# Two unread products of 512 columns behind the recurrence's last TensorE product, and one of 256 columns ahead of the router's feature products

## The chip, the cores and the metric

The kernel runs as one program on the 8 cores of one Trainium2 chip. Each core takes half of the 1024 positions of one of four sequences (512 positions, the "own" half) and keeps all intermediate results to itself; no core waits for another. Each core has five engines with instruction streams of their own: TensorE (PE, matrix products; its weight loads are listed as PEld), VectorE (DVE), ScalarE (ACT), GpSimd (POOL) and SyncE (SP, which here issues nearly all of the DMAs). They wait for each other by semaphores.

The metric is device microseconds of the slowest core, as the median of the runs. About 0.3% (1.5 us here) is what a measurement of this kernel can tell from no change.

## The reference, cut to what matters

The whole is a two-layer decoder: attention by a delta rule with a router, cross-attention, a ternary feed-forward layer, attention over a bank, a second cross-attention and a routed spline layer, each followed by `x = _layernorm(x + ...)`. The change lies in the first of these, between the end of its recurrence and its router:

```python
def step(S, inp):                                    # the recurrence, 32 rows at a time
    qi, ki, ui, wi = inp
    attn = jnp.where(mask_incl, jnp.einsum('bhid,bhjd->bhij', qi, ki), 0.0)
    u_i = ui - jnp.einsum('bhik,bhkd->bhid', wi, S)
    o_i = jnp.einsum('bhik,bhkd->bhid', qi, S) + jnp.einsum('bhij,bhjd->bhid', attn, u_i)
    S = S + jnp.einsum('bhci,bhcd->bhid', ki, u_i)
    return (S, o_i)
...
outs = [local_out, mid_out, delta_out, v_direct]     # four branches, (B, L, 4 heads, 64)
feats = []
for o_ in outs:
    feats.append(o_.mean(-1)); feats.append(jnp.var(o_, -1, ddof=1))
for i in range(4):
    for j in range(i + 1, 4):
        feats.append((outs[i] * outs[j]).mean(-1))
router_feat = jnp.concatenate([hidden_states] + feats, axis=-1)   # 256 + 56 features
h1 = jax.nn.silu(router_feat @ r_w1 + r_b1)                       # 624 hidden units
logits = (h1 @ r_w2 + r_b2).reshape(B, L, H, 4)
p = jax.nn.softmax(logits, -1)
p = p * (1.0 - 4.0 * FLOOR) + FLOOR
mixed = sum((p[..., i:i + 1] * outs[i] for i in range(4)))        # then two RMS norms
return o_n.reshape(B, L, H * dh) @ Wo
```

The rest is the same before and after.

## The kernel before, in words

All numbers are 32-bit floats here. TensorE carries out each such product of 128-row operands as two passes, so one `pe.matmul` in the code stands as two MATMULs in the trace. Activations are kept twice: by rows of 128 positions (`xa`, four tiles of 128 x 256) and turned (`xT`, two tiles of 128 features x 512 positions). `PS` is the PSUM, eight banks of 512 columns. `ident` is a 128 x 128 identity.

The program is written by hand as a row of blocks. In a block each engine has its own code; the order is the order of writing, and waits on semaphores stand in the code. At a block's end all five engines meet: an engine starts the next block only when all have come to the end of this one. (In the trace this wait is put down to PE's sequencer at the line of the block, "PEq L651" and "PEq L1387".) The two blocks that matter:

**The recurrence's block** (line 651). Its last TensorE work is, for the four own tiles, `less_wS`, `state` and `outputs` (lines 788 to 809), with the part of the router's first layer that reads `xT` put between them: `router_x(m_)` (lines 823 to 826) multiplies one of five groups of hidden units (125, 125, 125, 125, 124 of the 624) with the 256 hidden features and leaves the sums open in PSUM banks 4, 2, 3, 0 and 1 (`R1_BANKS`). The last two, `router_x(3)` and `router_x(4)`, end PE's part. DVE goes on with the sums of the last tile's features (lines 1288 and 1326 to 1330) and ends the block.

**The router's block** (line 1387, in `route`). In PE's order of writing:

1. four transposes of the features `F` into bank 7 (line 1413), two transposes of the context rows (line 1418);
2. the feature products (line 1423): five products of the turned features `fT`, 56 rows x 512 columns, onto the open sums, each released by ACT's copy of `fT` and each followed by one ACT `Silu` (line 1509);
3. one product that adds up the absolute values of the feed-forward weights (line 1426), which waits for two DVE sums (lines 1557, 1558) and on which DVE's scalings (lines 1560 to 1571) wait;
4. the logits (line 1433): 20 products of 16 columns, in two halves, each half released to DVE's softmax;
5. the rows of the relative bias (lines 1439, 1440), which ACT copies to `browsb` (lines 1519, 1520);
6. the joins of the four branches (line 1448): 32 products of 128 x 128 with `ident`, eight for each tile, as DVE weighs them (line 1592);
7. norms (lines 1457 and 1467), the output product (line 1474), the keys of the next stage (line 1495).

DVE ends the block with a layer norm (line 259), ACT with the ternary weights (line 1537). SP issues 32 loads at the block's start, in the order of the lists; the last is `bv` (2 MB). Then it waits for ACT's copy of the bias rows, stores them to DRAM (`biasrow`, line 1400), waits for that store to land, and issues 16 loads that read it back with a shift per row (`bias`, line 1407). Behind the last of them SP comes to the block's end. The next block (line 2479) starts on PE with the transposes of line 301.

Of the kernel before, what the change touches and what calls it, by code (L numbers as in the profile page):

```python
# [27 lines left out]
D = 256  # L28
# [44 lines left out]
BLK = 16  # L73
QD = 32
OWN_TAPS = 16
BROW = MEM - 1 + G


# [43 lines left out]
def decoder(nc, A, out):  # L122
    ctx = ExitStack()
    with ctx:
        def sb(name, shape, dt=F32, c=ctx):
            return c.enter_context(nc.sbuf_tensor(name, shape, dt))
# [8 lines left out]
        PS = ctx.enter_context(nc.psum_tensor("PS", [P, 8, 512], F32))  # L135
        biasrow = nc.dram_tensor("biasrow", (XH, BROW), F32).ap()
        counts = {}


        ident = sb("ident", [P, P])  # L140
# [7 lines left out]
        xT = sb("xT", [P, ND, G])  # L148
# [164 lines left out]
        def delta_attention(sems):  # L313
# [3 lines left out]
            with st:  # L317
# [20 lines left out]
                def tap_of(k):  # L338
                    if k < OWN_TAPS:
                        return T_own[:, :, :].rearrange("p t n -> p (t n)")[:, k * P:(k + 1) * P]  # L340
                    b, i = divmod(k - OWN_TAPS, 4)
                    return O4[:, b, i // 2, i % 2 * P:(i % 2 + 1) * P]
# [308 lines left out]
                with nc.Block() as block:  # L651
# [9 lines left out]
                    def _(pe):  # L661
# [161 lines left out]
                        def router_x(m_):  # L823
                            w = min(RM, RH - m_ * RM)
                            for c in range(ND):
                                pe.matmul(PS[0:w, R1_BANKS[m_], :], rw1[:, c, m_ * RM:m_ * RM + w], xT[:, c, :], start=c == 0, stop=False, skip_group_check=True)
# [65 lines left out]
                                router_x(2)  # L892
                        router_x(3)
                        router_x(4)

                    @block.scalar
                    def _(act):
# [435 lines left out]
        def route(retired):  # L1333
# [4 lines left out]
            with st:  # L1338
                def tb(name, shape, dt=F32):
                    return sb(name, shape, dt, st)  # L1340
# [14 lines left out]
                headmask = tb("headmask", [P, 2])  # L1355
                onehot = tb("onehot", [NBK, BROW])
                relb = tb("relb", [NBK, XH])
                browsb = tb("browsb", [XH, BROW])
                ones = tb("ones", [P, P])
# [27 lines left out]
                with nc.Block() as block:  # L1387
                    @block.sync
                    def _(sp):
# [13 lines left out]
                        for b in range(NEAR):  # L1403
                            for h in range(0, XH, 2):
                                slot = (h % 8) // 2 * 4 + h // 8 * 2
                                src = biasrow[h:h + 1, b * P:b * P + 1]
                                sp.dma_start(bias[:, b, slot:slot + 2, :], bass.AP(src.tensor, src.offset, [[1, P], [BROW, 2], [1, MEM]])).then_inc(bias_in, 16)

                    @block.tensor
                    def _(pe):  # L1410
# [6 lines left out]
                        for c in range(ND):  # L1417
                            m = pe.transpose(PS[:, 5, c * MEM:(c + 1) * MEM], ctok[:, c * P:(c + 1) * P], ident[0:MEM, 0:MEM])
                        m.then_inc(c_t, 1)
                        for m_ in range(RC):  # L1420
                            w = min(RM, RH - m_ * RM)
                            pe.wait_ge(ftc, 1)
                            pe.matmul(PS[0:w, R1_BANKS[m_], :], rw1f[:, m_ * RM:m_ * RM + w], fT[:, :], start=False, stop=True, skip_group_check=True).then_inc(r1, 1)
# [13 lines left out]
                        for n in range(2):  # L1437
                            w = min(512, BROW - n * 512)
                            pe.matmul(PS[0:XH, 3 + n, 0:w], relb[:, :], onehot[:, n * 512:n * 512 + w], start=True, stop=True)
                        pe.matmul(PS[:, 4, 2 * P:2 * P + XH], onehot[:, BROW - P:BROW], relb[:, :], start=True, stop=True).then_inc(b_p, 1)  # L1440

# [1108 lines left out]

        delta_sems = [ExitStack()]
        delta_attention(delta_sems)
        delta_only.close()
        cT = sb("cT", [P, ND, MEM])
# [169 lines left out]
```

## Time and profile before

| what | us |
|---|---|
| median of 3 runs (lowest, highest) | 490.38 (489.67, 491.13) |
| span of the profiled execution, slowest core (core 0); the fastest core | 488.1; 483.7 |
| PE busy in it | 402.3 (82%) |
| PEld, DVE, ACT, POOL busy | 308.5, 312.6, 216.4, 69.1 |
| DMA queues' mean | 42 GB/s |

No time is kept for the profiled execution apart from its span. Busy times are of core 0. A busy PE is not a PE at full speed: the clock that it is granted has two levels, 1.2 and 2.4 GHz, and a row's "PEclk" is the mean over the row's stretch (1.00: the upper level throughout; 0.50: the lower one).

### The profile page before, as it was taken

What the parts mean: (1) busy time and instruction counts of PE and PEld (TensorE: products, weight loads), DVE (VectorE), ACT (ScalarE), POOL (GpSimd) and SP (SyncE); (2) the same over time, 40 slices, a digit from 0 to 9 for tenths busy, and PEclk for the clock granted to TensorE, in tenths of its full rate; (3) what the DMA queues carried; (4) which work ended last, traced back from release to release, by engine and by line L of the source; (5) the groups of instructions that cost most, each with busy time, mean ns of one, the idle gap of its engine ahead of it and who ended that gap; (6) DMA issues with size and microseconds to landing.
All of it is one profiled execution on the core that took longest, in us unless ns stands there. A gap on an engine that the chain in (4) does not pass through costs nothing.

```text
span 488.1 us, 6746 instructions; the slowest of 8 cores (483.7 to 488.1 us)
## 1 busy us (share of the span) xinstructions
PE 402.3 (82%) x2201; PEld 308.5 (63%) x2203; DVE 312.6 (64%) x854; ACT 216.4 (44%) x602; POOL 69.1 (14%) x88
## 2 busy tenths in 40 slices
PE   2994998979889799869798888899999986995850
PEld 1463556869776378754677357588888875874520
DVE  0596894868988854754868988547502435477667
ACT  1566328774733233144765744122222474880200
POOL 7940114421019100001001100000000000001000
PEclk9987999999999755987799999999999898898585
DMA  7730000000023148650000042300000000000001
GB/s 184 168 107 3 0 1 1 1 2 1 1 62 111 31 117 202 99 182 3 3 0 0 16 158 52 121 2 0 1 0 1 0 1 2 0 2 0 1 0 43
DMA packets 22851, 20.51 MB, mean 42 GB/s; under 512 B 10523, under 2 KB 21304, under 8 KB 22304
## 3 DMA queue, kind: packets, MB, share of 16 engines
q1 hardware_dynamic: 22656, 20.04, 15.1%
q0 software_dynamic: 160, 0.04, 0.2%
q8 instruction: 17, 0.28, 0.2%
q14 instruction: 18, 0.15, 0.1%
HBM read 19.51 MB, written 0.56 MB: 41 GB/s over the span
## 4 chain that ended last, share of the span: by engine, by line
PE 34%; DVE 14%; ACT 6%; issue 3%; ACTq 0%; DVEq 0%
PE PS L2177 6%; PE PS L2184 6%; PE PS L1705 5%; PE PS L1687 3%; PE PS L2265 2%; ACT sc L1715 2%; PE PS L2141 2%; PE PS L2642 2%; DVE sc L1751 1%; PE PS L2257 1%; PE PS L301 1%; PE PS L1696 1%; PE PS L1818 1%; PE PS L1980 1%; PE PS L2155 1%
## 5 line engine op out<-in xcount | busy, mean ns | idle before, releaser
L2177 PE MATMUL PS<-bias,bk 128*128 128x256 f32 x128 | 32.8, 381 | 1.5 <-ACT bias L307 1.5
L2184 PE MATMUL PS<-bv,xvw 128*128 128x256 f32 x128 | 32.5, 379 | 0.0
L2218 ACT ACTIVATE xvw<-PS 128x256 f32<-128x256 f32 x32 | 12.3, 384 | 40.8 <-PE PS L2177 40.7
L1715 ACT ACTIVATE sc<-PS,minus_max,rq 128x78 f32<-128x78 f32 x64 | 25.7, 432 | 5.4 <-DVE minus_max L1744 5.3
L2534 POOL TENSOR_TENSOR resid<-xa,bet 128x512 f32<-128x512 f32 x2 | 2.5, 1263 | 176.4 <-DVE xa L259 176.4
L2177 PEld LDWEIGHTS PS<-bias,bk 128*128 128x128 f32 x128 | 24.0, 190 | 5.1 <-ACT bias L307 2.0
L2184 PEld LDWEIGHTS PS<-bv,xvw 128*128 128x128 f32 x128 | 24.3, 190 | 3.4
L1705 PE MATMUL PS<-xvw,pT 128*128 128x256 f32 x80 | 20.9, 417 | 0.2 <-ACT pT L1723 0.2
L1705 PE MATMUL PS<-O,pT 128*128 128x256 f32 x80 | 19.8, 402 | 0.2 <-ACT pT L1723 0.2
L1155 DVE SCALAR_TENSOR_TENSOR branch<-ywq,midw,branch 128x512 f32<-128x512 f32 x24 | 18.6, 774 | 0.3
L1705 PEld LDWEIGHTS PS<-xvw,pT 128*128 128x128 f32 x80 | 16.2, 209 | 3.6 <-issue 1.2
L492 DVE SCALAR_TENSOR_TENSOR acckv<-rawkv,convw,acckv 128x512 f32<-128x512 f32 x24 | 17.7, 808 | 0.6 <-ACT acckv L459 0.5
L1705 PEld LDWEIGHTS PS<-O,pT 128*128 128x128 f32 x80 | 16.0, 205 | 2.6 <-issue 0.4
L2265 PE MATMUL PS<-xT,ywq 128*128 128x256 f32 x64 | 15.3, 387 | 1.5 <-ACT xT L307 1.5
L1715 ACT ACTIVATE sc<-sc,minus_max 128x77 f32<-128x77 f32 x32 | 11.0, 347 | 11.0 <-DVE minus_max L1737 10.9
L1696 PE MATMUL PS<-ident,sc 128*128 128x128 f32 x80 | 11.5, 285 | 5.1 <-DVE sc L1751 5.1
L2227 DVE TENSOR_TENSOR xb<-xa,PS 128x512 f32<-128x512 f32 x2 | 1.4, 688 | 21.9 <-PE PS L2184 21.9
L1687 PE MATMUL PS<-O,hidden 128*128 128x160 f32 x64 | 12.8, 360 | 3.1 <-ACT spare L1718 2.3
L1723 ACT ACTIVATE pT<-PS 128x512 f32<-128x512 f32 (+1 forms) x24 | 11.2, 526 | 9.2 <-PE PS L1696 8.9
L307 ACT ACTIVATE xT<-PS 128x512 f32<-128x512 f32 x8 | 4.8, 597 | 23.5 <-PE PS L301 23.5
L1739 DVE TENSOR_REDUCE score_max<-PS 128x8 f32<-128x624 f32 (+1 forms) x12 | 9.7, 805 | 8.0 <-PE PS L1687 7.9
L692 PE MATMUL PS<-ywq,T_own 128*128 128x512 f32 x32 | 14.5, 595 | 0.0
(482 smaller groups left out, 1037.1 us busy)
## 6 DMA issues: line engine op xcount, KB each, us to landing
bk<-in_L_xattn_Wkv SPq DMA_DIRECT2D x1, 2048.0 KB
bv<-in_L_attn_k SPq DMA_DIRECT2D x1, 2048.0 KB, 12.4
bk<-in_L_attn_kT SPq DMA_DIRECT2D x1, 2048.0 KB, 9.4
bv<-in_L_attn_v SPq DMA_DIRECT2D x1, 2048.0 KB, 10.2
bias<-biasrow SPq DMA_DIRECT2D x16, 77.0 KB, 4.3
ywq<-in_L_ffn_w1T SPq DMA_DIRECT2D x1, 1024.0 KB, 6.9
ywo<-in_L_ffn_w2T SPq DMA_DIRECT2D x1, 1024.0 KB, 9.5
ywq<-in_L_xattn_Wq SPq DMA_DIRECT2D x1, 1024.0 KB, 6.7
```

Of the source, the lines that this page charges most:

```text
L492: do(dve.scalar_tensor_tensor(acc_of(o, own), raw_of(o, own, k), convw[:, o, k:k + 1], acc_of(o, own), ALU.mult, ALU.add), convd if k == K ...
L692: m = pe.matmul(PS[:, TAP_BANK, :], tap_of(k), window(0, k, KM), start=k == 0, stop=k == KM - 1)
L1155: do(dve.scalar_tensor_tensor(dst, v, by, dst, ALU.mult, ALU.add), br_r if job == len(taps) - 1 else None, lag=0 if same else 1)
L1687: m = pe.matmul(PS[:, bank, first * KP:(first + 2) * KP], lhs, rhs, start=True, stop=True)
L1696: m = pe.transpose(PS[:, 4 + n, k % 4 * P:(k % 4 + 1) * P], sc[:, b % 2, :, :].rearrange("p h m -> p (h m)")[:, k * P:(k + 1) * P], ident[ ...
L1705: m = pe.matmul(PS[:, 7, 0:D], pT[:, k, :], self.valued[:, k, :], start=k == 0, stop=k == KC - 1)
L1715: do(act.activation(sc[:, b % 2, s, 0:self.keys], src, ACT.Exp, bias=nm[:, b % 2, s:s + 1], scale=1.0 if self.rq is None else self.rq[:, b ...
L1723: do(act.activation(pT[:, ks[0]:ks[-1] + 1, :].rearrange("p k i -> p (k i)"), PS[:, 4 + n, 0:len(ks) * P], ACT.Copy), self.copied, lag=1)
L2177: m = pe.matmul(PS[:, 4 + k % 2, 0:W], bk[:, c, n * P:(n + 1) * P], xsT[:, c, half * W:(half + 1) * W], start=c == 0, stop=c == ND - 1)
L2184: m = pe.matmul(PS[:, 6 * half + i, 0:D], gl[:, k % 3, i * P:(i + 1) * P], bv[:, n, :], start=n == 0, stop=n == BC - 1)
L2218: do(act.activation(gl[:, k % 3, :], PS[:, 4 + k % 2, 0:W], ACT.Gelu), b_g)
L2265: m = pe.matmul(PS[:, base + 1 + j % 3, o % 2 * W:(o % 2 + 1) * W], ywq[:, c, o * P:(o + 1) * P], xT[:, c, half * W:(half + 1) * W], start ...
```

## The change

Two `pe.matmul` of `ident` with the 512 columns of `xT[:, 0, :]` go behind `router_x(4)`, at the end of PE's code in the recurrence's block. They write to PSUM bank 5, which nobody reads before it is written again. One `pe.matmul` of `ident` with the first 256 columns of `xT[:, 0, :]` goes into the router's block, behind the transposes of the context rows and ahead of the feature products. It writes to bank 6, which the logits write anew. No wait and no semaphore is added.

```diff
+KEEP_ROUTER = 2
...
                         router_x(3)
                         router_x(4)
+                        for _ in range(KEEP_ROUTER):
+                            pe.matmul(PS[:, 5, :], ident[:, :], xT[:, 0, :], start=True, stop=True)
...
                         for c in range(ND):
                             m = pe.transpose(PS[:, 5, c * MEM:(c + 1) * MEM], ctok[:, c * P:(c + 1) * P], ident[0:MEM, 0:MEM])
                         m.then_inc(c_t, 1)
+                        pe.matmul(PS[:, 6, 0:D], ident[:, :], xT[:, 0, 0:D], start=True, stop=True)
                         for m_ in range(RC):
                             w = min(RM, RH - m_ * RM)
                             pe.wait_ge(ftc, 1)
```

Nothing else moves on any engine. On PE, from the recurrence's last products to the logits (`rw` is the router's first, then its second weight, `gram` the context rows, `h` the hidden units; one row is one `pe.matmul` or several alike), there stood before:

```order
L826 MATMUL PS<-xT,rw 125x512 x2
L826 MATMUL PS<-xT,rw 124x512 x2
L651 UNCONDITIONAL_BRANCH
L1409 UNCONDITIONAL_BRANCH
L1413 MATMUL PS<-ident,F 56x128 x4
L1418 MATMUL PS<-ident,gram 128x77 x2
L1423 MATMUL PS<-fT,rw1f 125x512 x4
L1423 MATMUL PS<-fT,rw1f 124x512
L1426 MATMUL PS<-wsum,ones 128x2
L1433 MATMUL PS<-rw,h 128x16 x20
```

On PE at the same place there stands now (line numbers behind the first insertion are up by one to four):

```order
L827 MATMUL PS<-xT,rw 125x512 x2
L827 MATMUL PS<-xT,rw 124x512 x2
L897 MATMUL PS<-xT,ident 128x512 x2
L652 UNCONDITIONAL_BRANCH
L1412 UNCONDITIONAL_BRANCH
L1416 MATMUL PS<-ident,F 56x128 x4
L1421 MATMUL PS<-ident,gram 128x77 x2
L1423 MATMUL PS<-xT,ident 128x256
L1427 MATMUL PS<-fT,rw1f 125x512 x4
L1427 MATMUL PS<-fT,rw1f 124x512
L1430 MATMUL PS<-wsum,ones 128x2
L1437 MATMUL PS<-rw,h 128x16 x20
```

Three products came in, two ahead of the block's end and one behind its start; the other rows kept their places.

## Rows read from the trace of the kernel before

**Rows 1.** Windows of core 0 by stage: stretch, its length, busy us (instructions) by engine, PEclk, DMA share, GB/s.

```profile
163.07:165.10 2.03, 0.00 (x1) 0.03 (x1) 1.38 (x6) 0.02 (x1) 0.00 (x0) 1.00 0.00 0
...
166.44:175.30 8.86, 8.86 (x11) 3.17 (x11) 3.57 (x2) 2.88 (x5) 1.16 (x1) 0.50 0.41 92
175.70:184.40 8.70, 8.70 (x42) 8.66 (x43) 6.66 (x19) 2.14 (x4) 0.00 (x0) 0.50 0.42 107
...
186.94:193.00 6.06, 6.06 (x29) 6.06 (x29) 2.57 (x4) 3.40 (x6) 0.00 (x0) 0.50 0.99 295
193.10:207.10 14.00, 12.71 (x93) 11.37 (x92) 8.54 (x36) 1.98 (x6) 0.00 (x0) 1.00 0.60 112
```

**Rows 2.** Timeline of PE, core 0: start, us from first to last, line, tiles, passes [idle before].

```profile
24.62 1.84 PE L409 MATMUL PS<-wbeta,xpT 128*128 128x4 f32 x16
...
44.91 3.65 PE L667 MATMUL PS<-ident,kT 128*128 128x128 f32 x16 [7.09 <-PEq L369]
...
159.42 3.65 PE L826 MATMUL PS<-xT,rw 128*125 128x512 f32 x8
165.10 0.60 PE L1413 MATMUL PS<-ident,F 128*56 128x128 f32 x4 [2.03 <-PEq L651]
...
166.44 8.89 PE L1423 MATMUL PS<-fT,rw1f 56*125 56x512 f32 x10 [0.61 <-ACT fT L1503]
...
175.71 8.69 PE L1433 MATMUL PS<-rw,h 125*128 125x16 f32 x40
...
186.94 8.51 PE L1448 MATMUL PS<-ident,wO 128*128 128x128 f32 x48
195.29 0.95 PE L1457 MATMUL PS<-msw,mixsq 128*128 128x4 f32 x8
196.10 2.03 PE L1448 MATMUL PS<-ident,wO 128*128 128x128 f32 x16
...
210.55 1.73 PE L301 MATMUL PS<-ident,xa 128*128 128x128 f32 x7 [3.51 <-PEq L1387]
```

**Rows 3.** Timeline of DVE, core 0.

```profile
164.36 0.19 DVE L1330 TENSOR_SCALAR F<-s_ 128x64 f32<-128x64 f32 x1
...
167.74 2.28 DVE L1558 TENSOR_REDUCE wsum<-ywo 128x1 f32<-128x2048 f32 x1
175.96 0.16 DVE L1560 TENSOR_SCALAR finv<-PS 128x2 f32<-128x2 f32 x1 [5.95 <-PE PS L1426]
...
208.63 1.38 DVE L259 TENSOR_SCALAR xa<-xb,mv,rstd 128x256 f32<-128x256 f32 x4
```

**Rows 4.** Windows of core 0 elsewhere, with other products on PE.

```profile
25.80:29.10 3.30, 3.30 (x25) 2.82 (x26) 3.30 (x5) 1.17 (x4) 3.30 (x5) 1.00 0.74 241
29.20:32.50 3.30, 3.30 (x6) 1.24 (x5) 3.27 (x7) 2.42 (x5) 0.86 (x2) 0.50 0.00 0
...
46.30:49.60 3.30, 3.30 (x17) 3.30 (x16) 2.43 (x9) 3.30 (x8) 0.00 (x0) 0.50 0.00 0
49.70:53.00 3.30, 3.30 (x11) 1.62 (x10) 3.11 (x8) 2.32 (x5) 0.00 (x0) 1.00 0.00 0
...
157.00:158.10 1.10, 0.47 (x5) 0.31 (x4) 1.10 (x3) 0.53 (x2) 1.10 (x2) 1.00 0.00 0
```

**Rows 5.** Timeline of SP's DMA issues, core 0: start, us to issue, tiles.

```profile
183.07 0.43 SPq L201 DMA_DIRECT2D bv<-in_L_attn_k  x1
187.94 0.96 SPq L1400 DMA_DIRECT2D biasrow<-browsb  x1
195.63 9.25 SPq L1407 DMA_DIRECT2D bias<-biasrow  x16
```

**Rows 6.** DMA issues of 160 to 215 us: count, KB each, us to landing.

```profile
bv<-in_L_attn_k SPq DMA_DIRECT2D x1, 2048.0 KB, 12.4
...
biasrow<-browsb SPq DMA_DIRECT2D x1, 36.8 KB, 7.7
```

**Rows 7.** Span of the fastest core, with its mean granted clock.

```profile
core 3: 483.7 us, clock 0.910
```

## The prediction

> **What bounds the kernel now.** I read the windows by stage first, since a mean over the span hides a clock of two levels. Around the change they show a TensorE that is idle for the 2.03 us in which the block ends, still at the upper level, and then busy without a gap at the lower level (0.50) from the feature products to the middle of the joins; from 193.1 it is at the upper level again [rows 1]. A page's busy share calls that stretch full; it is full of slow work. The reader is to see that PE is the bound there: in the timeline of PE the feature products, the logits and the joins follow each other with no idle time noted, after a wait of 2.03 us for the block's end and one of 0.61 us for ACT's copy of the features [rows 2]. DVE waits 5.95 us for the one product behind the feature products [rows 3], so it is not DVE that holds the stage.
>
> Then the end of that stage. DVE ends it at 208.63 + 1.38 = 210.01, and PE starts the next block at 210.55, 0.54 later [rows 2, 3]. SP is the next latest: its last shifted load is issued by 195.63 + 9.25 = 204.88 [rows 5]. So DVE's chain has 5.1 us before it meets SP.
>
> **The change, part by part.** Times are those of core 0, whose span of 488.1 us is the profiled execution's own time; the median of the runs, 490.38, is 2.3 above it, and I carry a difference over as it is.
>
> *Two products of 512 columns behind the recurrence.* They are four passes. The eight passes of line 826 take 3.65 us at the upper level [rows 2], 0.456 each, so 4 x 0.456 = 1.82 and PE ends at 163.07 + 1.82 = 164.89. DVE ends the block at 164.36 + 0.19 = 164.55 [rows 3], and PE starts 0.55 later, at 165.10 [rows 2]. PE is now last by 0.34. If an engine comes to the meeting only when its products are done, the next block starts 0.34 later; if it comes when they are issued, not later at all. I take 0.34, as DVE's case shows a start behind the end of the last one. Nothing else is queued behind them on PE in this block.
>
> *One product of 256 columns.* Two passes of half the columns, 0.46 us at the upper level, ahead of products that have 0.61 us to wait for ACT anyway [rows 2]: nothing. At the lower level they take 0.91 and the feature products start 0.30 late.
>
> *The clock.* No row shows the price of a held clock directly, so each stretch is bounded by its length at both levels. At the block's end PE was idle for 2.03 us and lost the level shortly after; with the products 0.55 of it are left. A gap like that stands in the recurrence: 0.47 us busy of 1.10, and the level stays at 1.00 [rows 4]. So I expect the upper level through the block's end.
>
> *The feature products* take 8.89 us in 10 passes at the lower level [rows 2]; at 0.456 each they take 4.56, which is 4.33 less. The other end is no gain. I take the whole: they start within 2 us of full products. They do occupy 56 of the array's 128 rows, and in 8.86 us at the lower level they did not bring the clock back [rows 1], while transposes of 128 rows did [rows 4]; that is the doubt in this term. The product behind them waits for DVE's sums, ready at 167.74 + 2.28 = 170.02 [rows 3], or 170.4 with the later start; the feature products end at about 171.3, so no new wait.
>
> *The logits*, 40 passes of 16 columns, took 8.69 at the lower level; at the upper one the 8 passes of line 1457 (4 columns) took 0.95, 0.119 each [rows 2], so 40 take 4.75: between 0 and 3.94 saved. The nearest row by kind is the 4-column products of line 409. They begin at 24.62 [rows 2], and by 29.20 the level is 0.50, though PE was busy throughout [rows 4]. So narrow products lose the clock within 4.6 us, and here products of 56 rows stand ahead of them. I let it fall 1.2 us into the logits: ten passes at 0.119 in place of 8.69/40 = 0.217 save 1.0.
>
> *The joins* then start at 186.94 + 0.34 - 4.33 - 1.0 = 181.95, 4.99 earlier. Before, they ran at the lower level for 6.1 us, until 193.0 [rows 1, 2]. I keep that. The best case is all 64 passes at the upper level: 16 take 2.03 [rows 2], so 8.1 and 0.95 for the sums between them, against 196.10 + 2.03 - 186.94 = 11.19: 2.1 more. DVE's chain then ends at 210.01 - 4.99 = 205.02 (202.9 at best).
>
> *SP* does not go faster. Its list of loads starts with the block, 0.34 later. The store of the bias rows was issued at 187.94, 7.7 us before it landed; the 2 MB load ahead of it, issued at 183.07, took 12.4 [rows 5, 6]. Both land at about 195.5, so I take the store as held back by the load, and an earlier store as no gain. SP ends at 204.88 + 0.34 = 205.22, now 0.2 behind DVE. By "DMA: Bandwidth & Descriptors" of the Trainium skill (Queues, rings and completion order), each DMA engine takes the descriptors of a ring in the order of the ring; the two landings agree with that.
>
> *The sum.* The next block starts at 205.22 + 0.54 = 205.76 in place of 210.55: 4.79 earlier. What follows has the same work and its loads start with its blocks. So 488.1 - 4.8 = 483.3 for the span and 490.38 - 4.79 = 485.6 for the median.
>
> **The rivals.**
>
> *Held only half way.* The clock falls in the feature products, after five of ten passes: 0.34 - 2.17 = -1.83, and DVE's chain, not SP, ends the block. 488.6. For it: the 56 rows. Against it: nothing that shows such products at the upper level.
>
> *SP is not the bound.* The store lands with its issue and not with the big load, and the joins find the upper level early: DVE's chain alone counts, 210.01 - 202.9 = 7.1 less, 483.3. Against it: the equal landings [rows 6].
>
> *Given back later.* The clock falls in later stages too, and where it does depends on when they start. Core 3 has a mean clock of 0.910 and a span 4.4 us under core 0's [rows 7]; one stretch more or less on the lower level is worth that much between cores with one program. If the new start costs such a stretch: 490.38 - 4.8 + 4.4 = 490.0.
>
> *The clock falls anyway* (the change does not do what it says): the 0.34 at the meeting and the 0.30 for the small product at the lower level, 491.0. "TensorE: Matmul & The Clock Gate" of the Trainium skill (Part 4: PE-mode transpose) says that transposes don't count as work for the clock as products do; by that, the transposes of lines 1413 and 1418 would be as good as a gap, with one small product behind them, and this rival would be the likely one. The trace disagrees: from 46.3 to 49.6 PE did transposes alone (line 667 begins them), and the level was 1.00 by 49.7 [rows 2, 4].
>
> *Slower: the clock does not come back in the joins.* If they come with gaps, PE stays at the lower level to the block's end, where 12.71 us of PE work now run at the upper one [rows 1]. They would take 12.7 more; with half of that on the path, -4.8 + 6.4 = +1.6, 492.0. It decides if DVE weighs a tile slower than PE joins it. Against it: before, PE had no idle time in the joins [rows 2], and DVE's earlier release moves with PE's own.
>
> **How the numbers follow.** Forecast 0.55 (485.6; its own range 483.8 to 487.6); half way 0.13; SP not the bound 0.10; given back 0.08; falls anyway 0.08; slower 0.06. The range 482.6 to 489.9 leaves out the two at 491.0 and 492.0 and the best end of the third, some 0.17. What this measurement can tell from no change is 0.3%, 1.5 us: faster means under 488.9. Forecast and SP's rival are that, 0.65, and with most of the first rival 0.75; those at 490.0 and 491.0, with the rest, are "same", 0.19; the last, 0.06, is "slower".
>
> **What would show it.** A granted clock of 1.00 from the block's end to the last feature product, whose ten passes take about 4.6 us; 0.50 again within the logits; joins that start about 5 us earlier; SP's shifted loads ending at about 205, with all engines waiting for them and a start of the next block at about 205.8. I am wrong if the feature products run at 0.50 (the fall was not at the gap), if the store lands well before 195 (SP is not the bound), or if the block ends 5 us earlier and the end of the span does not.

## The result and the profile after

The changed kernel took 485.69 us in the median of four runs (484.44 to 487.45); the kernel before, run beside it, 490.73 (489.67 to 491.13). The ratio is 0.9909, with a 95% interval of 0.9882 to 0.9937: faster by 4.5 us. The forecast was 485.6. In some executions here and in the experiments, part of the chip ran at a lower clock: times and ratios below leave these out, and only the rows of the kernel with transposes come from one of them, where the feature products read the same on its four undisturbed cores (0, 1, 6 and 7) as on the other four.

The profiled execution took 485.99 us, with a span of 484.2 on its slowest core, core 1. All rows of after are of that core where nothing else is said; lines are numbered one to four higher than before. First the windows by stage, with the columns of [rows 1]:

```profile
162.30:164.20 1.90, 1.89 (x5) 0.57 (x3) 1.55 (x6) 0.00 (x0) 0.00 (x0) 1.00 0.00 0
...
165.84:170.40 4.56, 4.56 (x11) 1.83 (x11) 3.57 (x2) 2.88 (x5) 0.53 (x1) 1.00 0.42 80
170.57:177.80 7.23, 7.23 (x43) 7.19 (x43) 6.04 (x19) 2.32 (x4) 0.46 (x1) 0.61 0.80 165
180.38:188.50 8.12, 8.12 (x51) 8.12 (x50) 2.93 (x5) 4.05 (x8) 0.00 (x0) 0.67 0.75 86
188.50:200.10 11.60, 10.37 (x73) 9.07 (x71) 8.43 (x36) 1.32 (x4) 0.00 (x0) 1.00 0.58 167
```

The stretch that was empty on PE now holds 1.89 us of products, and the feature products behind it stand at 1.00, where they stood at 0.50 [rows 1]. The level falls in the logits (0.61 is a mean of both levels), in finer windows at about 172.2, 1.6 us after they start, and is back inside the joins, at about 185.8. The timeline of PE gives the lengths, to be set beside [rows 2]:

```profile
158.82 3.65 PE L827 MATMUL PS<-xT,rw 128*125 128x512 f32 x8
162.31 1.88 PE L897 MATMUL PS<-xT,ident 128*128 128x512 f32 x4
164.50 0.60 PE L1416 MATMUL PS<-ident,F 128*56 128x128 f32 x4 [0.32 <-PEq L652]
...
165.07 0.64 PE L1423 MATMUL PS<-xT,ident 128*128 128x256 f32 x2
165.84 4.55 PE L1427 MATMUL PS<-fT,rw1f 56*125 56x512 f32 x10
170.32 0.38 PE L1430 MATMUL PS<-wsum,ones 128*128 128x2 f32 x2
170.57 7.28 PE L1437 MATMUL PS<-rw,h 125*128 125x16 f32 x40
...
180.38 8.19 PE L1452 MATMUL PS<-ident,wO 128*128 128x128 f32 x48
...
206.23 1.94 PE L302 MATMUL PS<-ident,xa 128*128 128x128 f32 x8 [6.08 <-PEq L1390]
```

The last row is the new bound: PE waits 6.08 us for the end of the block, where it waited 3.51 [rows 2]. DVE's last work ends at 201.74 + 1.38 = 203.12, and DVE itself waits then (the first row is DVE's last work of the recurrence's block):

```profile
163.76 0.20 DVE L1333 TENSOR_SCALAR F<-s_ 128x64 f32<-128x64 f32 x1
...
201.74 1.38 DVE L260 TENSOR_SCALAR xa<-xb,mv,rstd 128x256 f32<-128x256 f32 x4
206.23 0.23 DVE L2544 CAST identb<-ident 128x128 bf16<-128x128 f32 x1 [3.10 <-PEq L1390]
```

The engine that all wait for is SP, as its timeline shows (start, us to issue), with its only longer wait below it (us in total, times, longest):

```profile
181.37 0.43 SPq L202 DMA_DIRECT2D bv<-in_L_attn_k  x1
181.84 7.62 SPq L1403 DMA_DIRECT2D biasrow<-browsb  x1
196.46 9.35 SPq L1410 DMA_DIRECT2D bias<-biasrow  x16
206.18 0.37 SPq L202 DMA_DIRECT2D ywq<-in_L_xattn_Wq  x1
```

```profile
SPq L1410 <- DMA biasrow<-browsb: 7.0, 1, 7.0
```

SP ends its shifted loads at 196.46 + 9.35 = 205.81, and PE starts 0.42 later. The store ahead of them landed 14.6 us after its issue, 7.7 before [rows 6], with the 2 MB load in front of it (us to landing in the last column):

```profile
bv<-in_L_attn_k SPq DMA_DIRECT2D x1, 2048.0 KB, 14.9
...
biasrow<-browsb SPq DMA_DIRECT2D x1, 36.8 KB, 14.6
```

181.37 + 14.9 = 196.27 and 181.84 + 14.6 = 196.44: both at the same time, as before. Behind the next block's start nothing was given back: 484.2 - 206.23 = 277.97 us, against 488.1 - 210.55 = 277.55 [rows 2]; the means over the eight cores are 277.4 and 277.3.

One core is not enough here, since each core has a clock of its own and the slowest of eight counts. The table gives the range over the cores of one profiled execution of each kernel, read from their timelines; the last three columns are counted from the end of the router's first-layer products (the end of line 826 before, 163.07 on core 0; 162.47 on core 1 of after).

| kernel | ratio to before [95%] | feature products, us | logits, us | joins end | SP's loads end | next block |
|---|---|---|---|---|---|---|
| before | 1 | 8.15 to 8.89 | 8.69 | 33.8 to 35.1 | 40.3 to 42.2 | 46.2 to 47.5 |
| after | 0.9909 [0.9882, 0.9937] | 4.55 | 6.0 to 7.7 | 27.2 to 28.8 | 38.2 to 43.3 | 39.6 to 43.8 |
| two 512s alone | 0.9951 [0.9933, 0.9969] | 4.55 to 6.48 | 6.0 to 8.7 | 27.1 to 32.1 | 39.1 to 44.4 | 41.0 to 44.9 |
| the 256 alone | 1.001 [0.9994, 1.0027] | 8.09 to 8.89 | 8.69 | 33.8 to 35.2 | 38.8 to 42.9 | 46.2 to 47.6 |
| after, store first | 0.9868 [0.9839, 0.9897] | 4.55 | 6.0 to 7.5 | 27.1 to 28.8 | 31.3 to 34.1 | 39.6 to 41.2 |
| before, store first | 0.9999 [0.9984, 1.0014] | 8.07 to 8.89 | 8.69 | 33.8 to 35.1 | 34.7 to 36.0 | 46.2 to 47.5 |
| transposes | 0.9872 [0.9796, 0.9948] | 4.55 | 6.0 to 7.7 | 27.2 to 28.8 | 38.8 to 42.0 | 39.6 to 42.5 |
| 32 rows | 0.9918 [0.9893, 0.9944] | 4.55 | 6.1 to 7.7 | 27.3 to 29.0 | 39.1 to 43.6 | 40.5 to 44.0 |
| four 512s | 0.992 [0.9884, 0.9956] | 4.55 | 5.8 to 8.1 | 28.9 to 30.5 | 40.9 to 43.9 | 41.3 to 44.3 |
| store first, 384 in the logits | 0.9972 [0.9947, 0.9997] | 4.55 | 7.2 to 11.5 | 24.9 to 33.1 | 31.4 to 34.4 | 37.4 to 45.5 |
| store first, 256 in the logits | 0.9939 [0.9916, 0.9962] | 4.55 | 7.7 to 10.7 | 28.9 to 32.2 | 31.0 to 33.7 | 41.3 to 44.6 |
| store first, again | 0.9876 [0.9853, 0.9899] | 4.55 | 6.2 to 7.6 | 27.2 to 28.8 | 30.7 to 33.0 | 39.6 to 41.2 |
| store first, four 512s in the logits | 0.9965 [0.9951, 0.998] | 4.55 | 8.1 to 13.0 | 25.8 to 33.9 | 31.3 to 36.1 | 38.2 to 46.4 |
| store first, eight 320s in the logits | 0.9834 [0.9819, 0.985] | 4.55 | 8.94 | 26.7 | 31.9 to 34.7 | 39.1 |

### The profile page after: what moved, and what is told of

It reads as the page before. It is cut to its first block, busy times and chain, and to the rows that moved or that the text cites. A ratio compares the mean times of both kernels' runs of the same rounds, so it can differ in the third digit from the quotient of the medians.

```text
span 484.2 us, 6760 instructions; the slowest of 8 cores (479.2 to 484.2 us)
## 1 busy us (share of the span) xinstructions
PE 400.3 (83%) x2209; PEld 307.6 (64%) x2209; DVE 312.8 (65%) x854; ACT 216.2 (45%) x602; POOL 69.5 (14%) x88
## 4 chain that ended last, share of the span: by engine, by line
PE 33%; DVE 14%; ACT 7%; issue 3%; ACTq 0%; DVEq 0%
PE PS L2181 6%; PE PS L2188 6%; PE PS L1709 4%; ACT sc L1719 3%; PE PS L1691 3%; PE PS L2269 2%; PE PS L2145 2%; PE PS L2646 2%; DVE sc L1755 1%; PE PS L2261 1%; PE PS L302 1%; PE PS L1822 1%; PE PS L1700 1%; PE PS L1984 1%; PE PS L2159 1%
## 5 line engine op out<-in xcount | busy, mean ns | idle before, releaser
L1709 PE MATMUL PS<-O,pT 128*128 128x256 f32 x80 | 18.3, 380 | 0.2 <-ACT pT L1727 0.2
L1691 PE MATMUL PS<-O,hidden 128*128 128x160 f32 x64 | 14.0, 385 | 3.4 <-ACT spare L1722 2.5
L1709 PEld LDWEIGHTS PS<-O,pT 128*128 128x128 f32 x80 | 14.8, 190 | 2.1 <-issue 0.4
L1691 PEld LDWEIGHTS PS<-O,hidden 128*128 128x128 f32 x64 | 12.6, 255 | 4.5 <-ACT spare L1722 3.6
## 6 DMA issues: line engine op xcount, KB each, us to landing
bv<-in_L_attn_k SPq DMA_DIRECT2D x1, 2048.0 KB, 14.9
```

Source lines behind the costliest of these rows:

```text
L1691: m = pe.matmul(PS[:, bank, first * KP:(first + 2) * KP], lhs, rhs, start=True, stop=True)
L1709: m = pe.matmul(PS[:, 7, 0:D], pT[:, k, :], self.valued[:, k, :], start=k == 0, stop=k == KC - 1)
```

## The experiments

The theory after the result: the clock, held through the block's end, shortens PE's chain, and SP's list, which does not shorten, ends the block on most cores. Its rivals: only one of the two parts does the work; SP is late but not what counts; the clock is held by something else than the products' being there.

**One part alone.** Edit of the first kernel, the product of 256 columns left out:

```diff
-                        pe.matmul(PS[:, 6, 0:D], ident[:, :], xT[:, 0, 0:D], start=True, stop=True)
```

> The changed kernel without its product of 256 columns; the two of 512 stay. Theory (the small product is needed to carry the clock past the start of the feature products): the clock is at 1.00 through the block's end, but falls in the feature products, whose ten passes then take 6 to 8 us in place of 4.55; 487 to 489 us. Rival (the gap at the block's end alone cost the clock): the feature products stay at about 4.6 us and the time is that of the changed kernel, 485 to 486.

Measured: 487.23 us in the median, ratio 0.9951. The feature products took 4.55 us on four cores (0, 2, 5, 6) and 6.17 to 6.48 on the other four. The row of core 0, then that of core 3, both with the 0.6 us in which PE waits for ACT ahead of them:

```profile
166.06 4.55 PE L1426 MATMUL PS<-fT,rw1f 56*125 56x512 f32 x10 [0.61 <-ACT fT L1506]
```

```profile
166.28 6.17 PE L1426 MATMUL PS<-fT,rw1f 56*125 56x512 f32 x10 [0.60 <-ACT fT L1506]
```

The two products alone hold the level over the block's end on every core, and half the cores lose it a little later, inside the feature products; their logits then take the 8.69 of before. The theory of this run held on those four, its rival on the other four. The small product costs nothing, since it fills a wait, and is worth some 2 us (ratio 0.9951 without it, 0.9909 with it). In the ten profiled executions here that have it behind a filled gap, the feature products took 4.55 on every core.

The second kernel has the small product and not the two large ones:

```diff
-                        for _ in range(KEEP_ROUTER):
-                            pe.matmul(PS[:, 5, :], ident[:, :], xT[:, 0, :], start=True, stop=True)
```

> The changed kernel without the two products of 512 columns; the one of 256 stays. Theory (the idle 2 us at the block's end lose the clock): 0.50 from about 165 us on, feature products at 8.9 us, 490 to 491.5 us, as before. Rival (the fall is decided at the start of the feature products): feature products at about 4.6 us, 485 to 486.5.

Measured: 489.74 us, ratio 1.001, as the theory said. PE's windows on core 6 show the level at 1.00 until the small product is done, and the fall early in the feature products:

```profile
166.90:168.00 1.10, 0.97 (x6) 0.57 (x5) 1.10 (x1) 0.78 (x2) 0.00 (x0) 1.00 0.12 20
168.00:171.00 3.00, 3.00 (x5) 1.20 (x5) 3.00 (x2) 0.75 (x2) 0.00 (x0) 0.58 0.42 107
```

The parts do not add up: 0 for one, 2.4 us for the other (0.0049 of 490), 4.5 for both.

**SP's order.** The 2 MB load is moved behind the store of the bias rows and the 16 shifted loads, in after and, as a control, in before:

```diff
-                        load(sp, bv[:, :, :], chunks(A["L1_attn_k"]), gram_in)
 ... (the store of the bias rows, the wait for it, the 16 shifted loads)
+                        load(sp, bv[:, :, :], chunks(A["L1_attn_k"]), gram_in)
```

> The changed kernel with SP's 2 MB load (bv) behind the store of the bias rows and the 16 shifted loads, not ahead of them. Theory (SP's shifted loads end the router's block in the changed kernel, and the big load holds the store back): the store lands within 4 us of its issue, SP has issued its shifted loads by 31 to 34 us after the last router product of the recurrence (41 to 43 before), DVE's layer norm ends the block at 40.7 and the next starts at 41.2; 482.5 to 485 us. Rival (the store takes long by itself, or the big load now collides with the next block's loads): no gain, 485.5 or more.

> The same order of SP's loads in the kernel before. Theory: there DVE ends the block 5 us after SP, so an earlier SP is worth nothing: 489.5 to 491.5. Rival (the big load slows something else in the block): 1 us or more faster.

Measured: 483.07 us for after with this order, ratio 0.9868, and in a later run 0.9876; 489.7 for before, ratio 0.9999. SP on the slowest core (5) of the first:

```profile
181.17 0.33 SPq L1401 DMA_DIRECT2D biasrow<-browsb  x1
184.13 9.46 SPq L1408 DMA_DIRECT2D bias<-biasrow  x16
193.63 0.47 SPq L202 DMA_DIRECT2D bv<-in_L_attn_k  x1
203.21 0.37 SPq L202 DMA_DIRECT2D ywq<-in_L_xattn_Wq  x1
```

The store takes 0.33 us to issue instead of 7.62, and the loads that wait for it start 184.13 - 181.17 = 2.96 after it, not 14.6. SP is done 9 us ahead of the block's end, and DVE's wait is that for a meeting where it came last:

```profile
203.25 0.23 DVE L2543 CAST identb<-ident 128x128 bf16<-128x128 f32 x1 [0.54 <-PEq L1390]
```

In before the same order sets SP free at 34.7 to 36.0 and the time does not move, since PE's chain ends later than that anyway: SP's list costs nothing before the change and, by the ratios, some 1.6 to 2.0 us after it. The intervals of these ratios touch that of after, so the size is uncertain; the rows are clearer, as SP is done ahead of DVE on all eight cores and the next block starts at 39.6 to 41.2 in place of 39.6 to 43.8. In the control the store landed 1.6 us after its issue at 187.56:

```profile
187.56 0.33 SPq L1398 DMA_DIRECT2D biasrow<-browsb  x1
189.20 9.06 SPq L1405 DMA_DIRECT2D bias<-biasrow  x16
```

In the changed kernel with this order it landed 2.9 to 6.4 us after its issue over the cores, within the 4 us of the theory on three of them only: SP issues it 5 us earlier there, right behind its other loads, and on core 3, where it took longest, the last of these landed at about 187.5 and the store at 187.7. So of the 7.7 and 14.6 us the greater part was the 2 MB load in front of it. "DMA: Bandwidth & Descriptors" of the Trainium skill (Queues, rings and completion order) says that each DMA engine takes up the descriptors of a ring in the order of the ring; the landings agree, 14.6 behind the 2 MB load, 6.4 behind smaller ones and 1.6 with nothing left in front.

**What holds the clock.** Three kernels change what PE does in the empty stretch. In the first, 16 transposes of 128 columns stand for the two products:

```diff
-                        for _ in range(KEEP_ROUTER):
-                            pe.matmul(PS[:, 5, :], ident[:, :], xT[:, 0, :], start=True, stop=True)
+                        for k in range(8 * KEEP_ROUTER):
+                            pe.transpose(PS[:, 5, k % 4 * P:(k % 4 + 1) * P], xT[:, 0, k % 4 * P:(k % 4 + 1) * P], ident[:, :])
```

> The two products of 512 columns behind the recurrence become 16 transposes of 128 columns of the same tile; the product of 256 columns stays. Sixteen such passes took 2.03 us in the joins at the upper level, against 1.88 us for the two products, so PE ends about 0.15 later and the next block's start moves by no more than that. Theory (the clock is held by what passes through the whole array, a transpose or a product): granted clock 1.00 from the block's end through the feature products, which take 4.55 us on all cores; 485.7 us, between 484.5 and 486.5. Rival (a transpose does not count as work for the clock): the gap is as long for the clock as it was before the change, the feature products take 8.1 to 8.9 us, and the time is that of the kernel with the small product alone or of the kernel before, 489.5 to 491.

Measured: 484.04 and 484.55 us in two executions, ratio 0.9872 with a wide interval; the rows of the stage say more than the time. PE on core 1:

```profile
160.30 1.91 PE L897 MATMUL PS<-ident,xT 128*128 128x128 f32 x16
162.51 0.60 PE L1416 MATMUL PS<-ident,F 128*56 128x128 f32 x4 [0.30 <-PEq L652]
...
163.85 4.55 PE L1427 MATMUL PS<-fT,rw1f 56*125 56x512 f32 x10
```

The feature products take 4.55 on all eight cores. Transposes held the level as the products did. "TensorE: Matmul & The Clock Gate" of the Trainium skill (Part 4: PE-mode transpose) says that a transpose does not count as busy for the clock as other products do; by that the rows would read 8.1 to 8.9, as with the small product alone. The measurement decides: here they count.

In the second kernel the two products stay and use 32 of the 128 rows:

```diff
-                            pe.matmul(PS[:, 5, :], ident[:, :], xT[:, 0, :], start=True, stop=True)
+                            pe.matmul(PS[:, 5, :], ident[0:32, :], xT[0:32, 0, :], start=True, stop=True)
```

> The two products of 512 columns behind the recurrence use 32 of the array's 128 rows (contraction over 32 partitions); their columns, passes and busy time stay, 1.88 us, and so does the product of 256 columns. Theory (rows that are not occupied hold the clock less, as 10 passes over 56 rows at 0.50 did not bring it back in the kernel before): the clock falls before or early in the feature products, which take 6 to 8.9 us; 488 to 490.7 us. Rival (busy time alone holds the clock): feature products at 4.55 us on all cores and 485.7 us.

Measured: 486.40 us, ratio 0.9918, and 4.55 on all cores. The theory of this run missed, its rival held: products over a quarter of the rows kept the level here. On core 5:

```profile
162.79 1.98 PE L897 MATMUL PS<-xT,ident 32*128 32x512 f32 x4
...
166.41 4.55 PE L1427 MATMUL PS<-fT,rw1f 56*125 56x512 f32 x10
```

The third has four products of 512 columns:

```diff
-KEEP_ROUTER = 2
+KEEP_ROUTER = 4
```

> Four products of 512 columns behind the recurrence in place of two, the product of 256 columns as in the changed kernel. Theory (the block's meeting waits for the end of PE's products, and PE can start 0.31 after its last one): the four end about 3.7 us after the router's products, the next block's first transposes start at 4.0 after them in place of 2.03, and everything behind is 1.9 later, the loads on SP too, which start with the block; the clock is as in the changed kernel: 487.6 us. Rival (PE comes to the meeting when its products are issued): the start stays at 2.03 and the time at 485.7 us.

Measured: 486.2 us, ratio 0.992. PE on core 4:

```profile
162.59 3.60 PE L897 MATMUL PS<-xT,ident 128*128 128x512 f32 x8
166.49 0.60 PE L1416 MATMUL PS<-ident,F 128*56 128x128 f32 x4 [0.30 <-PEq L652]
```

PE begins the next block 0.30 after its own last product, 3.73 us after the router's products on all cores, in place of 2.03. So the meeting does wait for the end of PE's products, and the theory held for that. It expected all of the 1.7 us in the time; the ratios differ by 0.5 us, but each has an interval of 1.3 to 1.8 us to either side, so the time decides neither for all of it nor for nothing. The rows show that the shift is passed on, and that something else moves the cores as well. The joins end at 28.9 or 30.5, where they ended at 27.2 or 28.8 in after, 1.7 later for either kind of core; but five cores of eight are of the earlier kind here and two in after, so the mean moves by 1.1. (The same code of PE has six and four of the earlier kind in the two runs with the store first, so this number changes from execution to execution.) SP's loads end 1.4 later in the mean of the cores (0.6 for the latest), and the next block starts 1.0 later (0.6 for the latest).

**The level in the logits.** From the version with the store first, unread products go between the logits' products, behind the third of each five. Two expectations of mine count eight of them; the 40 passes are 20 products, so there are four.

```diff
+                                    if m_ == 2:
+                                        pe.matmul(PS[:, 2, 0:384], ident[:, :], xT[:, 0, 0:384], start=True, stop=True)
```

> The kernel with the store of the bias rows first, and in addition one unread product of 384 columns behind the third of every five passes of the logits, 8 in all. At the upper level one takes about 0.7 us (two of 512 columns took 1.88), so they add 5.6 us of PE work to logits that would take some 4.4 at that level. Theory (narrow products lose the clock, wide ones between them hold it, and what is saved in the joins is more than what is paid): granted clock 1.00 from the block's end to the end of the joins, logits of 9 to 10 us in place of 6.0 to 7.5, joins of 64 passes in 8 to 9 us in place of 10.4; the next block starts about 39.5 to 40.5 after the router's products in place of 39.6 (six cores) and 41.2 (two), because all cores now agree: 482 to 484 us, against 483.3. Rival (the clock falls all the same): logits and fillers at the lower level, 2 to 5 us more than without them, 485.5 to 488.

> As the kernel with eight unread products of 384 columns in the logits, with 256 columns each: 0.47 us each at the upper level, 3.8 in all. Theory: the level holds with these too, logits of about 8 us, joins of 8 to 9, the next block's start at 38 to 39 after the router's products: 481.5 to 483 us. Rival (too few wide columns, the level falls within the logits on some cores): joins at the lower level as before, and 484 to 486 us.

> The kernel with the store of the bias rows and the shifted loads ahead of the 2 MB load, run once more beside the two kernels with products in the logits: 483.3 us as before, feature products at 4.55 us on all cores, and the next block's start 39.6 or 41.2 after the router's products by the core's clock in the joins, with SP done by 34.

Measured: 487.8 us with 384 columns, 486.6 with 256, 483.5 without: both are losses. With 384 the theory held on two cores, where the level stays to the end of the joins and the next block starts at 37.4; on a third it fell just ahead of the joins (39.0), and on five the rival held, at 45.5. With 256 no core kept the level to the joins, as its rival said. The time is that of the slowest core, so three better cores are worth nothing.

Two more, one with wider products and one with more of them:

```diff
-                                        pe.matmul(PS[:, 2, 0:384], ident[:, :], xT[:, 0, 0:384], start=True, stop=True)
+                                        pe.matmul(PS[:, 2, :], ident[:, :], xT[:, 0, :], start=True, stop=True)
```

> As the kernel with unread products of 384 columns in the logits (there are four of them, one to each five products of two passes), with 512 columns each. With 384 the level held to the joins on three cores, whose next block started 37.4 to 39.0 after the router's products, and fell during the second unread product on five, where it started 45.5 after. Theory (the share of wide columns in the logits decides, and 384 is at the edge): with 512 the level holds on all cores, each unread product takes some 0.22 us more, the next block starts at 38.3 on all, 0.9 earlier than the mean of the kernel with the store first and 2.9 earlier than its later cores: 480.5 to 482 us. Rival (what the cores do at the second unread product does not hang on its width): as with 384, some cores at 45 to 46, 486 to 488 us.

```diff
-                                    if m_ == 2:
-                                        pe.matmul(PS[:, 2, 0:384], ident[:, :], xT[:, 0, 0:384], start=True, stop=True)
+                                    if m_ in (1, 3):
+                                        pe.matmul(PS[:, 2, 0:320], ident[:, :], xT[:, 0, 0:320], start=True, stop=True)
```

> As the kernel with four unread products of 384 columns in the logits, but eight of 320, one to every two or three products. They take 4.4 us at the upper level in place of 2.6. Theory (the share of wide columns decides): the level holds on all cores, the next block starts at 39.1 to 39.3 after the router's products on all, 481 to 483 us. Rival (each stretch of narrow products must be kept short, and the share alone is not it): with stretches half as long the level holds here even if it does not with four products of 512. If it falls here too: 47 or later, 488 to 491 us.

Measured: 488.65 us with four of 512 columns, again three cores at 38.2 to 39.8 and five at 46.4, so the theory of that run missed. The same place on two of its cores, first core 2, then core 6 (the second unread product and the logits behind it):

```profile
172.69 1.10 PE L1438 MATMUL PS<-xT,ident 128*128 128x512 f32 x2
173.64 1.18 PE L1436 MATMUL PS<-rw,h 125*128 125x16 f32 x10
```

```profile
173.65 1.98 PE L1438 MATMUL PS<-xT,ident 128*128 128x512 f32 x2
175.42 2.16 PE L1436 MATMUL PS<-rw,h 125*128 125x16 f32 x10
```

One program, the same row, and twice the time from there on: core 6 lost the level while a wide product ran, core 2 never did.

With eight of 320 columns the level held on all eight cores: 482.16 us (481.61 to 482.20), ratio 0.9834, the best of all. The windows and PE's rows of the slowest core, 5:

```profile
169.90:178.00 8.10, 8.10 (x46) 5.93 (x45) 5.88 (x16) 3.99 (x7) 1.17 (x1) 1.00 0.60 113
178.00:186.00 8.00, 8.00 (x57) 6.67 (x57) 6.44 (x14) 3.51 (x7) 0.00 (x0) 1.00 0.51 115
```

```profile
182.35 5.62 PE L1453 MATMUL PS<-ident,wO 128*128 128x128 f32 x48
...
203.07 1.94 PE L302 MATMUL PS<-ident,xa 128*128 128x128 f32 x8 [3.52 <-PEq L1390]
```

The logits are longer (8.94 us against 6.0 to 7.6), 48 passes of the joins take 5.62 in place of 8.19 in after, and the next block starts at 39.1 on every core. The best cores gain little over the version without (39.6), the late ones 2.1 us (41.2); as the slowest counts, that is the gain, some 0.9 to 1.3 us in the medians and 1.7 to 2.1 by the ratios. Its interval lies just below that of the second run of the version without (0.9853 to 0.9899) and overlaps that of the first (0.9839 to 0.9897), so the size of this last step is less sure than that of the others. Theory and rival of this run both fit what it gave. Whether it is the greater sum of columns or the shorter stretches of narrow products that tells the two kernels apart stays open: the last one changed both.

## Why the prediction was right or wrong, point by point

- *The meeting*, +0.34: this term was mis-sized; it is 0. The meeting waits for PE's products to end, as I took it (the kernel with four shows it), but I added the 0.55 us that follow DVE's end to PE's end, and took that end 0.10 late (1.82 after the router's products; measured 164.19 - 162.47 = 1.72). From PE's own end it is 0.31. DVE's own work ends at 163.96, 0.54 before the start, so the two come together, and 164.50 is still 2.03 after the router's products.
- *The 256-column product*, nothing: right. It lies in ACT's wait, and feature products that follow it at once are the same 1.34 us behind the block's start as before. What I did not price is what it was worth: without it half the cores lose the level early, 1.6 to 1.9 us each in the feature products, and the gain in the logits with it.
- *The feature products*, -4.33: 8.89 to 4.55, -4.34. The doubt about 56 rows did not come true.
- *The logits*, -1.0: -1.41 on core 1 (8.69 to 7.28), -1.0 to -2.7 over the cores. The level fell in them, as said, 1.6 us in on core 1, where I let it fall 1.2 us in. The row that I leaned on is less clean than I read it: the 4-column products end at 28.26, products of 512 columns run from 28.11, and the level fell among these, at about 29.2.

```profile
26.33 1.93 PE L409 MATMUL PS<-wbeta,xT 128*128 128x4 f32 x16
28.11 5.38 PE L403 MATMUL PS<-xT,wqkv 128*128 128x512 f32 x8
```

- *The joins*, 4.99 earlier: 5.96 earlier at the start (17.91 against 23.87) and 6.29 at the end (28.77 against 35.06). Of the 1.3 beyond the forecast the meeting and the logits make up 0.75; 0.2 is the product for the weights' sums (0.38 us against 0.58), which I had left at its old time, and 0.3 a level that came back sooner within the joins, which I had said I keep. DVE's chain therefore ended 1.3 us ahead of the forecast: 40.65 against 205.02 - 163.07 = 41.95 after the router's products.
- *SP*, the end of its loads at 205.22 - 163.07 = 42.15: on core 1 43.34, 1.2 later; over the cores 38.2 to 43.3. The mechanism was right (the store lands with the load, an earlier store gains nothing, and SP is then the last); the load's landing was mis-sized, 14.9 us where I carried over 12.4. From SP's end to PE's start it is 0.42, where I took DVE's 0.54. It is a bound on six cores; on cores 5 and 7 DVE is still last.
- *The sum*, 4.79 earlier: 43.76 against 47.48 on the slowest cores of the two profiles, 3.7, and 5.2 in the mean of the eight; the medians differ by 5.0 and the ratio says 4.5. The closeness of 485.69 to 485.6 is thus partly luck: a chain 1.3 better than forecast is hidden behind a list of loads that is 1.2 worse.
- *The rivals.* "SP is not the bound" was wrong for this kernel, and its price of 483.3 is what the kernel takes once that list is mended (483.07 and 483.5). "Given back later" did not occur, by the 277.97 us behind the block. "The clock falls anyway" and "slower" did not either: the feature products took 4.55 on all cores, and the level came back in the joins, at about 185.8 on core 1. "Held only half way" is what half the cores do when the 256-column product is missing.

Why the 2 MB load takes 14.9 us on core 1 and less elsewhere was not tested; the ends of SP's list vary by 5 us between cores of one execution, and by 3.0 to 5.3 in the experiments that keep its order.

## What to carry over

Read the granted clock by stage, and where it falls behind a meeting of the engines, ask what PE could do in that gap that nobody waits for: 1.9 us of unread products that end no later than the meeting needs cost nothing here and, with a small one that fills the next wait, saved 4.3 us in the products behind them. Then look for the next latest engine at the meeting before the change is made, since a list of DMAs in which a small, awaited store stands behind a 2 MB load costs nothing until the chain ahead of it gets shorter. And judge a clock edit on all cores, by its worst: two edits that helped at most three cores of eight made the kernel slower than without them.

## What the runs showed of the hardware that I had not expected

- Transposes (16 in 1.91 us) and products over 32 of 128 rows (1.98 us) held the upper level over the block's end as well as full products did.
- Narrow products did not: logits of 16 columns lost it with PE busy for 7.23 of 7.23 us.
- The same instructions on cores of one chip kept the level or lost it: 4.55 or 6.17 us for the feature products, 1.10 or 1.98 for one unread product in the logits.
- SP itself was held for 7.62 us in issuing one store of 36.8 KB right behind a 2 MB load (3.58 to 7.62 over the cores), and for 0.33 to 0.43 with the load moved behind it.
